# Edge and expert loop of a graph network layer: running sums first, message pieces between output copies

## The chip, the cores and the metric

The kernel runs on one core of a Trainium2 chip. A core has five engines that run their own instruction streams and meet at semaphores: TensorE (PE) multiplies matrices into PSUM, VectorE (DVE) and ScalarE (ACT) work element by element, GpSimd (POOL) here mostly issues gathers, and SyncE (SP) issues plain transfers. The metric is the device time of one execution in microseconds (us), lower being better. The kernel before took 2298.08 us, the median of three runs (2295.53 to 2299.83).

## The reference, cut to what matters

The whole program is four layers on 3,125 nodes with 256 features. The change lies in the second, a graph attention that scores a mixture of four experts. Its core is this (a softmax over the edges that arrive at a node needs the sum of the exponentials and the weighted sum of the messages):

```python
h = (x_flat @ W_gat).reshape(M, HEADS, NUM_EXPERTS)           # 4 heads x 4 experts
e = leaky_relu(a_src[src] + a_dst[dst], negative_slope=0.2)   # 32768 edges and self loops
ee = jnp.exp(e - e_max[dst])
denom = segment_sum(ee, dst)
agg = segment_sum(h[src] * (ee / denom[dst])[:, :, None], dst)
...                                                            # agg gives gates: top 2 of 4 experts
for ei in range(NUM_EXPERTS):
    hh = gelu(x @ W1[ei] + b1[ei])                             # 256 -> 512
    out = out + g[..., None] * (hh @ W2[ei] + b2[ei])          # 512 -> 256
```

The gates need the edges' sums, but the experts' outputs do not need the gates. So the kernel computes all four experts' ungated outputs in the same loop in which it works through the edges, and gates them afterwards.

## The kernel before, in words

**Tiling.** Nodes lie in 25 tiles of 128 (NT), handled in 5 groups of 5 tiles (NG, GT). The edges, sorted by destination tile, fill 280 slots of 128 edges, each slot belonging to one destination tile. The loop has 20 steps, a step n being one node group g and one expert e, and each step also handles 14 slots (STEP). The loop over groups is a hardware loop for the middle three, with its first and last passes written out.

**A step on PE.** First the *hidden phase* (L1466): four blocks of 128 hidden features, each eight matmul instructions into one half of PSUM tensor `ex_ps1`, and behind each block a quarter of the next step's *look-ups* (L1436), matmuls that fetch the destination nodes' values of the edges (`gat_gd`). Then the *output phase* (L1480): five node tiles, each eight matmul instructions into one of the two halves of `ex_ps2`, and behind each of the first four a quarter of this step's *slot sums* (L1449), which add up the messages of the 128 edges of a slot by destination node into `gat_acc`. Every message is split into three bf16 numbers (PARTS) that are multiplied one by one.

**ACT** runs the gelu of each hidden block (L1322), the exponential of the scores (L1326), and copies the source indices of a step's gathers (L1311). Gelu and exponential need different function tables, which a table load exchanges. **POOL** issues 14 gathers a step of source rows (L1304) once the indices are there. **SP** stores a step's outputs and loads a row of destination indices.

**A step on DVE**, in this order: messages from the exponentials (L1390, L1394), wait until PE has done the previous slot sums, split the messages into parts (L1398, L1401), add the previous step's 14 slot sums onto the running sums (L1376, after L1370 has loaded each slot's tile number), next step's one-hots (L1344), the operands of the look-ups of the step after that (L1349, L1351), five output copies that add the expert's bias (L1415), and the next step's scores (L1360 to L1364).

What sets the order are the semaphores. PE's slot sums wait for the parts (`s_mv`) and for the running sums (`s_add`), since both steps' slot sums use the same PSUM bank; output tile k+2 waits for output copy k (`s_ye`); the messages wait for the exponentials (`s_ee`), these for the scores (`s_ev`), and these for the look-ups (`s_gd`) and the gathered rows. `s_msg` tells ACT that the gathered rows have been read, so that the indices of step n+2 may be put out.

## Time and profile before

| | |
|---|---|
| median of three runs | 2298.08 us |
| the profiled execution | 2295.99 us, span of the profile 2294.2 us |
| mean granted TensorE clock | 0.806 |
| busy, share of the span | PE 75%, DVE 50%, POOL 50%, ACT 34% |

The span in 40 slices of 57.4 us; the loop lies in slices 15 to 25. A digit is the busy share in tenths, PEclk the granted TensorE clock in tenths:

```profile
PE   0557777777798748888888881379999889955998
PEld 0345444444444626666666660243343333323776
DVE  7766555555543433333333337755555555565434
ACT  0089988888243722222222223220000000003231
POOL 1577777777500047555555512247777777750000
PEclk9799999999999559988888885665555665556999
```

A busy share tells how much an engine had to do, and not whether others waited for it; for that the waits and the timeline of one step are read. "Idle before" in a row is the time in which the engine stood still ahead of that instruction, and the name behind the arrow is what ended it. A group of matmuls is written as one row; PE's instructions overlap, so a row's end can lie behind the next row's start.

### The profile page before, as it was taken

The numbers are of one execution on the slowest core, as the hardware profiler recorded it, in microseconds if no ns is written. First come the engines' busy times: TensorE is split into PE (matmuls) and PEld (weight loads), VectorE is DVE, ScalarE is ACT, GpSimd is POOL, SyncE is SP. The second block draws the span as 40 slices with busy tenths as digits, with TensorE's granted clock in tenths as the row PEclk, the third lists the DMA queues.
The fourth block names the chain that finished last, engine by engine and source line by source line (L and its number), as shares of the span: only waits on it lengthen the run. The fifth ranks groups of instructions, "written<-read, shape, count | busy, mean of one in ns | idle before, by whom it ended". The sixth has DMA issues, their size and how long they took to land. (4 is left out here: it accounts for less than half of the span.)

```text
span 2294.2 us, 30357 instructions
## 1 busy us (share of the span) xinstructions
PE 1718.3 (75%) x6936; PEld 1076.9 (47%) x6936; DVE 1158.1 (50%) x3350; ACT 790.8 (34%) x2190; POOL 1142.1 (50%) x1141
## 2 busy tenths in 40 slices
PE   0557777777798748888888881379999889955998
PEld 0345444444444626666666660243343333323776
DVE  7766555555543433333333337755555555565434
ACT  0089988888243722222222223220000000003231
POOL 1577777777500047555555512247777777750000
PEclk9799999999999559988888885665555665556999
DMA  4233333333300211111111115033333333321000
GB/s 138 63 106 105 105 104 104 105 105 104 83 2 0 84 33 47 45 47 53 52 45 45 45 26 240 30 97 105 105 105 104 105 105 105 105 60 46 12 23 22
DMA packets 89571, 172.92 MB, mean 75 GB/s; under 512 B 29879, under 2 KB 53032, under 8 KB 89512
## 3 DMA queue, kind: packets, MB, share of 16 engines
q0 software_dynamic: 49280, 113.04, 18.6%
q1 hardware_dynamic: 40232, 59.23, 7.5%
q8 instruction: 20, 0.33, 0.1%
q14 instruction: 39, 0.32, 0.0%
HBM read 148.59 MB, written 23.60 MB: 75 GB/s over the span
## 5 line engine op out<-in xcount | busy, mean ns | idle before, releaser
L774 POOL DMA_INDIRECT mp_rows<-rows_table,mp_idx x840 | 808.8, 963 | 326.7 <-issue 278.9
L823 PE MATMUL mp_ps<-mp_rows,mp_hot 128*128 128x257 f32 x1680 | 739.9, 544 | 213.6 <-DMA mp_rows<-rows_table,mp_idx 157.0
L823 PEld LDWEIGHTS mp_ps<-mp_rows,mp_hot 128*128 128x128 f32 x1680 | 338.6, 243 | 604.1 <-DMA mp_rows<-rows_table,mp_idx 400.5
L807 DVE TENSOR_TENSOR acc<-acc,mp_ps 128x257 f32 x840 | 355.4, 423 | 348.0 <-PE mp_ps L823 194.2
L1304 POOL DMA_INDIRECT gat_gs<-gat_src_table,gat_ix x280 | 291.9, 1043 | 233.5 <-ACT gat_ix L1311 152.0
L793 DVE TENSOR_SCALAR mp_hot<-iota,mp_drel 128x128 f32<-128x128 f32 x864 | 212.4, 307 | 125.0 <-issue 118.6
L1480 PE MATMUL ex_ps<-ex_w,ex_hh 128*128 128x256 f32 x800 | 242.0, 455 | 13.2 <-ACT ex_hh L1322 13.2
L749 ACT COPY mp_drel<-slot_dst 128x3 f32 (+1 forms) x280 | 52.1, 186 | 535.4 <-PE mp_ps L823 454.0
L1466 PE MATMUL ex_ps<-acc,H 128*128 (+1 forms) x640 | 194.6, 449 | 0.3 <-ACT ex_hh L1322 0.3
L1480 PEld LDWEIGHTS ex_ps<-ex_w,ex_hh 128*128 128x128 f32 x800 | 172.9, 228 | 40.9 <-issue 12.1
L1322 ACT ACTIVATE ex_hh<-ex_ps,ex_b 128x640 f32<-128x640 f32 x80 | 63.4, 793 | 353.7 <-PE ex_ps L1466 353.5
L666 ACT ACTIVATE es_dist<-iota_q,es_q_neg 128x280 f32<-128x280 f32 x260 | 135.0, 519 | 29.0 <-PE es_table L681 29.0
L681 PE MATMUL es_table<-es_cum,es_onehot 128*128 128x280 f32 x520 | 144.5, 401 | 0.0
L1466 PEld LDWEIGHTS ex_ps<-acc,H 128*128 128x128 f32 x640 | 119.4, 194 | 41.3 <-issue 2.4
L672 ACT ACTIVATE es_onehot<-es_span,es_key,es_key_neg 128x128 f32<-128x128 f32 x260 | 126.2, 486 | 20.6 <-issue 20.6
L1415 DVE TENSOR_TENSOR ex_yo<-ex_ps,ex_b 128x256 f32<-128x256 f32 x100 | 42.2, 423 | 144.3 <-PE ex_ps L1480 144.3
L1376 DVE TENSOR_TENSOR gat_sums<-gat_sums,gat_acc 128x20 f32 x280 | 49.0, 175 | 121.6 <-issue 121.6
L674 ACT ACTIVATE es_cum<-es_dist 128x280 f32<-128x280 f32 x260 | 109.2, 420 | 0.0
L681 PEld LDWEIGHTS es_table<-es_cum,es_onehot 128*128 128x128 f32 x520 | 99.1, 191 | 18.9
L668 ACT ACTIVATE es_span<-iota,es_r_neg 128x128 f32<-128x128 f32 x260 | 100.3, 386 | 0.0
L1892 PE MATMUL moe_ps<-moe_ht,moe_w 128*128 x320 | 88.8, 439 | 10.0 <-ACTq L1911 10.0
L1156 POOL PARTITION_ALL_REDUCE gat_gall<-gat_gmax x1 | 0.4, 390 | 186.3 <-DVE gat_gmax L1129 186.3
(375 smaller groups left out, 1682.2 us busy)
## 6 DMA issues: line engine op xcount, KB each, us to landing
mp_rows<-rows_table,mp_idx POOLq DMA_INDIRECT x840, 2.7
expert_outputs<-ex_yo SPq DMA_DIRECT2D x20, 640.0 KB, 3.0
gat_yst<-expert_outputs SPq DMA_DIRECT2D x4, 2560.0 KB, 23.6
gat_drow<-gat_dst_rows SPq DMA_DIRECT2D x20, 448.0 KB, 3.6
gat_gs<-gat_src_table,gat_ix POOLq DMA_INDIRECT x280, 2.4
rows_table<-H SPq DMA_DIRECT2D x5, 640.0 KB, 3.9
rows_table<-lin_out SPq DMA_DIRECT2D x5, 640.0 KB, 3.3
X<-in_x SPq DMA_DIRECT2D x1, 3072.0 KB
```

The lines of the kernel that those rows point to most:

```text
L666: nc.scalar.activation(self.dist[:, w + j, :], iota_q[:, :], ACT.Abs, bias=self.q_neg[:, bass.ds(n * SETS + j, 1)])
L668: nc.scalar.activation(self.span[:, w + j, :], iota[:, :], ACT.Abs, bias=self.r_neg[:, bass.ds(n * SETS + j, 1)])
L672: nc.scalar.activation(self.row_hot[:, z + j, :], self.span[:, w + j, :], ACT.Relu, bias=self.key[:, bass.ds(n * SETS + j, 1)], scale=self ...
L674: last = nc.scalar.activation(self.slot_hot[:, z + j, :], self.dist[:, w + j, :], ACT.Relu, bias=1.0, scale=-1.0)
L681: last = nc.tensor.matmul(self.table[:, 0:GSLOTS], self.row_hot[:, z + j, :], self.slot_hot[:, z + j, :], start=False, stop=False, skip_gr ...
L774: pool.indirect_dma_start(out=rows[:, k, 0:D], out_offset=None, in_=rows_d, in_offset=bass.IndirectOffsetOnAxis(ap=idx[:, k:k + 1], axis=0 ...
L793: last = nc.vector.tensor_scalar(hot[:, k, :], iota[:, :], drel[:, k:k + 1], None, ALU.is_equal)
L807: last = nc.vector.tensor_tensor(to, to, ps[:, (u % 2) * UNIT + k, 0:RW], ALU.add)
L823: last = nc.tensor.matmul(ps[:, (u % 2) * UNIT + k, 0:RW], hot[:, u * UNIT + k, :], rows[:, u * UNIT + k, :], start=True, stop=True)
L1304: pool.indirect_dma_start(out=gs[:, k, :], out_offset=None, in_=srct_d, in_offset=bass.IndirectOffsetOnAxis(ap=ix[:, k:k + 1], axis=0)).th ...
L1466: last = nc.tensor.matmul(p1[:, m % 2, n, 0:HN], w1[:, c, e, m * P:(m + 1) * P], HT[:, c, bass.ds(g * GN + n * HN, HN)], start=(c == 0), s ...
L1480: last = nc.tensor.matmul(p2[:, v % 2, 0:D], hh[:, c, k * P:(k + 1) * P], w2[:, c, e, :], start=(c == 0), stop=(c == KF - 1))
```

## The change

Only the order of the work and one buffer change; every sum is formed from the same terms.

- On DVE a step now begins with the running sums of the step before, then come the next step's scores, and then the output copies. Behind copy 0 stand the next step's one-hots, behind copy 1 the look-ups' operands, behind copy 2 the next step's messages and their first part, behind copy 3 the other two parts. The messages and parts of step 0 are made ahead of the loop.
- On ACT the exponential of the next step stands behind the step's last gelu, where that of the present step stood behind its first.
- The parts have two buffers, and the wait of the first part for PE's earlier slot sums is gone. The running sums' own wait for them stays.

```diff
-                parts = u("gat_parts", [P, STEP, PARTS, TW], bf16)
+                parts = u("gat_parts", [P, 2, STEP, PARTS, TW], bf16)
...
+                        def weights(e, n):
+                            act.wait_ge(s_ev, n + 1)
+                            nc.scalar.activation(ee[:, half(e), :], ev[:, half(e), :], ACT.Exp).then_inc(s_ee, 1)
...
+                        weights(0, 0)
...
-                                    if m == 0:
-                                        act.wait_ge(s_ev, g * NE + (e + 1))
-                                        nc.scalar.activation(ee[:, half(e), :], ev[:, half(e), :], ACT.Exp).then_inc(s_ee, 1)
                                     if m == 1 and not (final and e >= NE - 2):
-                                        act.wait_ge(s_msg, g * NE + (e + 1))
-                                        put(e, (g * NE + (e + 2)) * STEP)
+                                        act.wait_ge(s_msg, n + 1)
+                                        put(e, (n + 2) * STEP)
+                                if not (final and e == NE - 1):
+                                    weights(e + 1, n + 1)
...
+                        messages(0, 0)
+                        for q in range(PARTS):
+                            split(0, q)
...
-                                dve.wait_ge(s_ee, g * NE + (e + 1))
-                                V.tensor_tensor(
-                                    msg[:, :, 0:HK].rearrange("p t (h k) -> p t h k", k=NE),
...
-                                dve.wait_ge(s_mm, g * NE + (e + 1))
-                                for q in range(PARTS):
-                                    V.tensor_copy(parts[:, :, q, :], msg[:, :, :]).then_inc(s_mv, 1)
...
                                 if first and e == 0:
                                     dve.sem_inc(s_add, 1)
                                 else:
-                                    add_up(g * NE + (e - 1), g * NE + (e + 1))
-                                if not last_step:
-                                    one_hots(e + 1, g * NE + (e + 1))
-                                if not (final and e >= NE - 2):
-                                    dve.wait_ge(s_gd, g * NE + (e + 1))
-                                    lookups(e, g * NE + (e + 2), g * 32 + 16 * (e // 2 + 2))
-                                dve.wait_ge(s_free, g * NE + (e + 1))
+                                    add_up(n - 1, n + 1)
+                                if more:
+                                    scores(e + 1, n + 1, g * 32 + 16 * ((e + 1) // 2 + 1))
+                                dve.wait_ge(s_free, n + 1)
                                 for k in range(GT):
                                     dve.wait_ge(s_y, g * (NE * GT) + (e * GT + k + 2))
                                     V.tensor_tensor(yo[:, e % 2, k * D:(k + 1) * D], p2[:, (e * GT + k) % 2, 0:D], b2[:, e, :],
                                                     ALU.add).then_inc(s_ye, 1)
-                                if not last_step:
-                                    scores(e + 1, g * NE + (e + 1), g * 32 + 16 * ((e + 1) // 2 + 1))
+                                    if k == 0 and more:
+                                        one_hots(e + 1, n + 1)
+                                    if k == 1 and ahead:
+                                        dve.wait_ge(s_gd, n + 1)
+                                        lookups(e, n + 2, g * 32 + 16 * (e // 2 + 2))
+                                    if k == 2 and more:
+                                        messages(e + 1, n + 1)
+                                        split(e + 1, 0)
+                                    if k == 3 and more:
+                                        for q in range(1, PARTS):
+                                            split(e + 1, q)
...
-                                                            parts[:, k, part, :], start=(part == 0), stop=(part == PARTS - 1))
+                                                            parts[:, e % 2, k, part, :], start=(part == 0), stop=(part == PARTS - 1))
```

The new `messages` and `split` hold the lines that stood in the step before, `split(e, q)` being one round of the old loop over the parts, written to half `e % 2` of the buffer.

The order of DVE's instructions before, from the one-hots behind the running sums to the first output copy (an ISA row is a wait or register instruction, `ex_yo` the output copy, `gat_hot` the one-hots, `gat_hot_t` and `gat_td_now` the look-ups' operands):

```order
L1344 TENSOR_TENSOR gat_hot<-iota,gat_dlo 128x1792
L1349 ISA
L1349 COPY gat_td_now<-gat_td_slot 128x336
L1350 REGISTER_ALU
L1351 TENSOR_SCALAR gat_hot_t<-gat_drow,pidx 128x1792
L1414 REGISTER_ALU
L1415 TENSOR_TENSOR ex_yo<-ex_ps,ex_b 128x256
```

All of it stands ahead of the first output copy. Four copies on, DVE before at the end of the same step, from the last output copy to the next scores (`gat_ev`), messages (`gat_msg`) and first part (`gat_parts`):

```order
L1415 TENSOR_TENSOR ex_yo<-ex_ps,ex_b 128x256
L1360 TENSOR_TENSOR gat_ev<-gat_gs,gat_gd 128x56
L1362 SCALAR_TENSOR_TENSOR gat_ev<-gat_ev 128x56
L1364 TENSOR_TENSOR gat_ev<-gat_ev,gat_gd 128x56
L1390 TENSOR_TENSOR gat_msg<-gat_gs,gat_ee 128x14x16
L1394 COPY gat_msg<-gat_ee 128x14x4
L1398 CAST gat_parts<-gat_msg 128x14x20
```

Here no output copy stands between these rows. DVE in the changed kernel, from the last running sum of a step to its second output copy:

```order
L1382 TENSOR_TENSOR gat_sums<-gat_sums,gat_acc 128x20
L1366 TENSOR_TENSOR gat_ev<-gat_gs,gat_gd 128x56
L1368 SCALAR_TENSOR_TENSOR gat_ev<-gat_ev 128x56
L1370 TENSOR_TENSOR gat_ev<-gat_ev,gat_gd 128x56
L1425 TENSOR_TENSOR ex_yo<-ex_ps,ex_b 128x256
L1350 TENSOR_TENSOR gat_hot<-iota,gat_dlo 128x1792
L1425 TENSOR_TENSOR ex_yo<-ex_ps,ex_b 128x256
L1355 COPY gat_td_now<-gat_td_slot 128x336
L1357 TENSOR_SCALAR gat_hot_t<-gat_drow,pidx 128x1792
L1425 TENSOR_TENSOR ex_yo<-ex_ps,ex_b 128x256
```

The scores stand between the running sums and the first output copy now, and the one-hots behind that copy. DVE further on in such a step of the changed kernel, from its third output copy to its last:

```order
L1425 TENSOR_TENSOR ex_yo<-ex_ps,ex_b 128x256
L1389 TENSOR_TENSOR gat_msg<-gat_gs,gat_ee 128x14x16
L1393 COPY gat_msg<-gat_ee 128x14x4
L1398 CAST gat_parts<-gat_msg 128x14x20
L1401 TENSOR_TENSOR gat_msg<-gat_msg,gat_parts 128x280
L1424 REGISTER_ALU
L1425 TENSOR_TENSOR ex_yo<-ex_ps,ex_b 128x256
L1398 CAST gat_parts<-gat_msg 128x14x20
L1401 TENSOR_TENSOR gat_msg<-gat_msg,gat_parts 128x280
L1398 CAST gat_parts<-gat_msg 128x14x20
L1424 REGISTER_ALU
L1425 TENSOR_TENSOR ex_yo<-ex_ps,ex_b 128x256
```

What stood in one block ahead of the running sums stands between single output copies. ACT before, from a step's first gelu (`ex_hh`) to the indices for the gathers (`gat_ix`), with the exponential (`gat_ee`) between two table loads:

```order
L1322 ACTIVATE ex_hh<-ex_ps,ex_b 128x640
L1326 ACT_TABLE_LOAD
L1326 ACTIVATE gat_ee<-gat_ev 128x56
L1321 REGISTER_ALU
L1322 ACT_TABLE_LOAD
L1322 ACTIVATE ex_hh<-ex_ps,ex_b 128x640
L1311 ISA
L1311 COPY gat_ix<-gat_src 128x14
```

ACT in the changed kernel, from a step's last gelu to the next step's first:

```order
L1329 ACTIVATE ex_hh<-ex_ps,ex_b 128x640
L1316 ACT_TABLE_LOAD
L1316 ACTIVATE gat_ee<-gat_ev 128x56
L1326 REGISTER_ALU
L1328 REGISTER_ALU
L1329 ACT_TABLE_LOAD
L1329 ACTIVATE ex_hh<-ex_ps,ex_b 128x640
```

The exponential moved from behind the first gelu to behind the last; two table loads a step remain.

## Rows read from the trace of the kernel before

**Rows 1.** Waits from 835 to 1375 us: engine, line; for whom; total, times, longest (us)
```profile
PE gat_acc L1449 <- DVE gat_sums L1376: 67.1, 19, 4.5
```

**Rows 2.** Timeline of PE in one step: start, us, engine, line, operation, names, [idle <-releaser]
```profile
1012.88 0.47 PE L1436 MATMUL gat_gd<-gat_td_now,gat_hot_t 128*128 128x8 bf16 x12
1014.00 1.99 PE L1480 MATMUL ex_ps<-ex_w,ex_hh 128*128 128x256 f32 x8 [0.66 <-ACT ex_hh L1322]
1019.37 0.40 PE L1449 MATMUL gat_acc<-gat_parts,gat_hot 128*128 128x20 bf16 x9 [3.37 <-DVE gat_sums L1376]
1019.61 3.76 PE L1480 MATMUL ex_ps<-ex_w,ex_hh 128*128 128x256 f32 x8
...
1023.53 2.88 PE L1480 MATMUL ex_ps<-ex_w,ex_hh 128*128 128x256 f32 x8
```

**Rows 3.** Timeline of PE, the loop's first output phase and its last
```profile
860.33 1.99 PE L1480 MATMUL ex_ps<-ex_w,ex_hh 128*128 128x256 f32 x8 [0.67 <-ACT ex_hh L1322]
...
864.50 1.97 PE L1480 MATMUL ex_ps<-ex_w,ex_hh 128*128 128x256 f32 x8
...
870.46 2.32 PE L1466 MATMUL ex_ps<-acc,H 128*128 x8
...
881.24 1.99 PE L1480 MATMUL ex_ps<-ex_w,ex_hh 128*128 128x256 f32 x8 [0.66 <-ACT ex_hh L1322]
...
1366.43 2.00 PE L1480 MATMUL ex_ps<-ex_w,ex_hh 128*128 128x256 f32 x8 [0.88 <-ACT ex_hh L1322]
...
1380.36 1.97 PE L1480 MATMUL ex_ps<-ex_w,ex_hh 128*128 128x256 f32 x8
```

**Rows 4.** Busy us of each engine in two stretches, PEclk, DMA share, GB/s
```profile
860.30:870.40 10.10, 10.07 (x82) 8.72 (x83) 1.70 (x4) 0.00 (x0) 7.63 (x9) 1.00 0.10 10
1019.40:1026.50 7.10, 7.10 (x47) 5.64 (x47) 3.37 (x6) 0.00 (x0) 5.58 (x6) 0.58 0.05 6
```

**Rows 5.** Timeline of DVE, first and last of 14 running-sum adds
```profile
1011.73 0.17 DVE L1376 TENSOR_TENSOR gat_sums<-gat_sums,gat_acc 128x20 f32 x1 [1.04 <-issue]
...
1019.04 0.17 DVE L1376 TENSOR_TENSOR gat_sums<-gat_sums,gat_acc 128x20 f32 x1 [0.28 <-issue]
```

**Rows 6.** Timeline of ACT in the same step
```profile
1006.40 1.28 ACT L1326 ACT_TABLE_LOAD   x1
1007.69 0.25 ACT L1326 ACTIVATE gat_ee<-gat_ev 128x56 f32<-128x56 f32 x1
...
1009.95 0.19 ACT L1311 COPY gat_ix<-gat_src 128x14 int32 x1
```

**Rows 7.** Timeline of DVE in the loop's first step
```profile
848.41 0.21 DVE L1360 TENSOR_TENSOR gat_ev<-gat_gs,gat_gd 128x56 f32<-128x56 f32 x1 [13.58 <-DMA gat_gs<-gat_src_table,gat_ix]
...
849.59 0.39 DVE L1390 TENSOR_TENSOR gat_msg<-gat_gs,gat_ee 128x224 f32<-128x224 f32 x1 [0.39 <-ACT gat_ee L1326]
...
851.08 0.36 DVE L1398 CAST gat_parts<-gat_msg 128x280 bf16<-128x280 f32 x1
...
852.50 2.03 DVE L1344 TENSOR_TENSOR gat_hot<-iota,gat_dlo 128x1792 bf16<-128x1792 f32 x1
...
854.60 0.68 DVE L1351 TENSOR_SCALAR gat_hot_t<-gat_drow,pidx 128x1792 bf16<-128x1792 bf16 x1
862.43 0.43 DVE L1415 TENSOR_TENSOR ex_yo<-ex_ps,ex_b 128x256 f32<-128x256 f32 x1 [7.15 <-PE ex_ps L1480]
```

**Rows 8.** Timeline of POOL: gathers of the first steps and of a later one
```profile
845.93 0.94 POOL L1304 DMA_INDIRECT gat_gs<-gat_src_table,gat_ix  x1 [0.30 <-issue]
847.17 0.94 POOL L1304 DMA_INDIRECT gat_gs<-gat_src_table,gat_ix  x1 [0.30 <-issue]
...
864.43 0.94 POOL L1304 DMA_INDIRECT gat_gs<-gat_src_table,gat_ix  x1 [0.30 <-issue]
...
1010.94 0.94 POOL L1304 DMA_INDIRECT gat_gs<-gat_src_table,gat_ix  x1 [8.40 <-ACT gat_ix L1311]
...
1019.74 2.34 POOL L1304 DMA_INDIRECT gat_gs<-gat_src_table,gat_ix  x1 [0.30 <-issue]
```

More of the change, by code:

```diff
@@ L1315, in _ @@
                             put(e, e * STEP)
+                        weights(0, 0)
                         def group(g, final):
                             for e in range(NE):
+                                n = g * NE + e
                                 act.wait_ge(s_y, g * (NE * GT) + (e * GT + 1))
@@ L1377, in add_up, with messages, split @@
                             last.then_inc(s_add, 1)
+                        def messages(e, n):
+                            r = half(e)
+                            dve.wait_ge(s_ee, n + 1)
+                            V.tensor_tensor(
+                                msg[:, :, 0:HK].rearrange("p t (h k) -> p t h k", k=NE),
+                                gs[:, r, HEADS:TW].rearrange("p t (h k) -> p t h k", k=NE),
+                                ee[:, r, :].unsqueeze(3).to_broadcast([P, STEP, HEADS, NE]), ALU.mult).then_inc(s_msg, 1)
+                            V.tensor_copy(msg[:, :, HK:TW], ee[:, r, :])
+                            dve.drain()
+                        def split(e, q):
+                            V.tensor_copy(parts[:, e % 2, :, q, :], msg[:, :, :]).then_inc(s_mv, 1)
+                            dve.drain()
+                            if q + 1 < PARTS:
+                                V.tensor_tensor(msg[:, :, :], msg[:, :, :], parts[:, e % 2, :, q, :], ALU.subtract)
+                                dve.drain()
                         for e in range(2):
@@ L1382, in _ @@
                         scores(0, 0, 16)
+                        messages(0, 0)
+                        for q in range(PARTS):
+                            split(0, q)
                         def group(g, final, first=False):
                             for e in range(NE):
-                                r = half(e)
                                 n = g * NE + e
-                                last_step = final and e == NE - 1
-                                dve.wait_ge(s_ee, g * NE + (e + 1))
-                                V.tensor_tensor(
-                                    msg[:, :, 0:HK].rearrange("p t (h k) -> p t h k", k=NE),
-                                    gs[:, r, HEADS:TW].rearrange("p t (h k) -> p t h k", k=NE),
-                                    ee[:, r, :].unsqueeze(3).to_broadcast([P, STEP, HEADS, NE]), ALU.mult).then_inc(s_msg, 1)
-                                V.tensor_copy(msg[:, :, HK:TW], ee[:, r, :])
-                                dve.drain()
-                                dve.wait_ge(s_mm, g * NE + (e + 1))
-                                for q in range(PARTS):
-                                    V.tensor_copy(parts[:, :, q, :], msg[:, :, :]).then_inc(s_mv, 1)
-                                    dve.drain()
-                                    if q + 1 < PARTS:
-                                        V.tensor_tensor(msg[:, :, :], msg[:, :, :], parts[:, :, q, :], ALU.subtract)
-                                        dve.drain()
+                                more, ahead = not (final and e == NE - 1), not (final and e >= NE - 2)
                                 if first and e == 0:
```

## The prediction

> **What bounds the kernel now.** I read the page's slices first: between roughly 835 and 1,380 us TensorE (PE) is the busiest engine, yet its clock stands at 8 tenths while the neighbouring dense stretches show 9. The table of waits of that stretch names the reason: PE's slot sums waited 19 times for VectorE's (DVE's) running sums, 67.1 us in all, 4.5 us at the longest [rows 1]. There are 20 steps (5 node groups by 4 experts), so it is every step but the first. The reader should then follow one step on PE's timeline [rows 2]: the look-ups end at 1013.35, the first output tile's matmuls (L1480, call it copy 0) start at 1014.00 after 0.66 us for the last gelu, and the slot sums behind them start only at 1019.37, after 3.37 us of idling. Then the next output tile takes 3.76 us and the one after it 2.88 us, against 1.97 us for the same eight matmuls elsewhere [rows 3]. The windows view says why: the granted clock is 0.58 over 1019.4 to 1026.5 and 1.00 over 860.3 to 870.4 [rows 4], so after that idle time most of the work ran at 1.2 GHz and not 2.4 GHz.
>
> What PE waits for is a queue on DVE. It splits the messages into pieces, then adds up 14 slot sums, first at 1011.73, last at 1019.04 [rows 5], and PE may not overwrite the PSUM sums before that. Before those adds DVE stood still for the exponentials, which need a table load on ScalarE (ACT) of 1.28 us [rows 6].
>
> A step without the wait is in the trace: step 0 has nothing to add up. Its output phase runs from 860.33 to 870.46, 10.13 us at full clock, and its successor's hidden phase, slowed by nothing, brings the next output phase at 881.24 [rows 3]. So a clean step is 20.91 us, with the 0.66 us for the last gelu inside it. The other 18 intervals, 881.24 to 1366.43, take 485.19 us, 26.96 us each.
>
> **The change part by part.** *Adds first.* DVE now adds up step n-1 right behind step n-1's last output copy, beside PE's hidden phase. From a copy's end to the last add I take 1.04 us of idle plus 7.49 us (1011.73 to 1019.22), 8.5 us [rows 5]. The last copy ends about 0.6 us into the hidden phase (copy issued as the matmuls end, 0.43 us [rows 7]), so the adds end 9.1 us into it. PE needs them behind output tile 0, 10.78 + 2 = 12.8 us in. The wait of 67.1 us goes, with 3.7 us to spare. Nothing is computed less: 14 adds a step stay 14.
>
> *Scores* now stand behind the adds and wait for the look-ups, which end 0.65 us ahead of the output phase [rows 2]; they take 0.8 us (848.41 to 0.39 us ahead of 849.59 [rows 7]) and are done 0.2 us after the output phase has begun, while the first output copy is wanted 2.1 us into it. Cost nothing in a steady step. They also wait for their 14 gathered rows; POOL issued a whole set in 847.17 to 865.37, 18.2 us, with all of DVE's pieces running beside it [rows 8], and the set of step n+2 is released after the second gelu of step n, now without waiting for messages. From there, some 6 us into the hidden phase, 0.8 + 18.2 + 2.5 us (first gather behind its index copy, the set, landing) is 27.5 us; it is wanted 20.91 + 10.1 = 31.0 us in. Slack 3.5 us.
>
> *Exponential behind the last gelu.* It ends 1.28 + 0.25 us after that gelu [rows 6], 1.4 us into the output phase; the messages that read it start behind output copy 2, at 6.6 us. The 2 to 3 us that DVE used to wait for it vanish, but DVE had them in front of the adds, so this is part of the same gain. The gelu table comes back with the next step's first gelu. Its load stands ahead of that gelu's wait for PE, behind only the wait for the last output tile, so it lies beside the first hidden matmuls (2.4 us against 1.28). Were it behind them, the first gelu would end 2.4 + 1.28 + 0.8 = 4.5 us into the phase, and PE wants its buffer at 5.0: nothing either way, as a lower end, and 0 gained as the other.
>
> *Pieces between output copies.* Two output buffers: tile k+2 needs copy k. Relative to the output phase's start PE's tiles start at 0, 2.05, 4.17, 6.2 and 8.3, ending at 10.13 [rows 3]. DVE: copy 0 at 2.1 to 2.5; one-hots 2.03 us (its length at 852.50 [rows 7]), to 4.55; copy 1 to 5.0, wanted 6.2; look-ups' two operations 0.75 us (to 855.28, behind one-hots that end at 854.53), to 5.75; copy 2 at 6.2 to 6.6, wanted 8.3; messages and first piece 1.49 us (849.59 to 851.08), to 8.1; copy 3 at 8.2 to 8.65; the other pieces 1.42 us (851.08 to 852.50), to 10.1; copy 4 at 10.25 to 10.7. The tightest is copy 1, 1.2 us ahead. So I cost the spread at nothing; if that cover went, each late copy would cost its lateness plus the slow clock behind it, up to another 2.7 us a step.
>
> *Two buffers for the parts* remove the wait of the first cast for PE's previous sums; it is what allows pieces of n+1 to be written while PE sums step n. No instruction is added.
>
> One thing in the rows speaks against this. DVE's message pieces were done while POOL stood idle before 1010.94 and now lie where POOL issues gathers [rows 8]. A row shows one gather of 2.34 us instead of 0.94, at 1019.74, when DVE made the one-hots. But the set at 847.17 met every one of these operations and still took 18.2 us, so my sum has no term for it. The Trainium skill ("SBUF — State Buffer", section "SBUF: two separate sides") says that a VectorE operation in a two-port mode and a GpSimd operation lock each other out for a whole instruction, and that descriptors written by GpSimd then wait; by it the sum would be that of rival (a) below, not the one worked out here.
>
> *First step.* Here the new order costs. Scores of step 1 now stand ahead of output copy 0 of step 0, and step 1's gathers are still being issued: the last starts at 864.43 [rows 8]; by step 0's (score at 848.41, last gather 845.93, so 2.5 us) it lands at 866.9. Scores 0.8, copy 0 0.5: PE's third tile starts at 868.3, not 864.50 [rows 3], 3.8 us late, and then pays the slow clock as in rows 2: (3.76 - 1.97) + (2.88 - 1.97) = 2.7. Together 6.5 us lost once. The bounds are 0 (the wait vanishes if gathers land earlier) and 8.
>
> **The sum.** 18 intervals: 485.2 - 18 x 20.91 = 485.2 - 376.4 = 108.8 us gained. Last output phase: 1366.43 to its end at 1380.36 + 1.97 = 1382.33 is 15.9 us, clean 10.1: 5.8 gained. First step: 6.5 lost. The tail, the last add-up, stays. Net 108.1 us. The profiled execution took 2295.99 us (span 2294.2), so it would be 2187.9; the median of the runs is 2.1 us above that execution, so I forecast 2298.1 - 108.1 = 2190 us.
>
> **Rivals.** (a) *The stall moves to POOL.* DVE holds gathers up, and a set takes longer than the 20.9 us of a step. For it: rows 8's 2.34 us. Against: 18.2 us a set, 2.7 us free. All of DVE's moved operations in full, 0.4 + 0.2 + 3 x 0.3 + 2 x 0.45 = 2.4, with look-ups 0.9, one-hots 2.0 on 14 x 1.25 = 17.5, give 22.8 a set, 1.9 more a step; 18 x 1.9 = 34 us: 2224. This is what the Trainium skill's lock ("SBUF — State Buffer") would do if every piece met a gather.
>
> (b) *Copies come late.* DVE's pieces in the output phase run longer or start later than in rows 7, so PE waits 1 to 2 us at tile 3 each step, partly at the slower clock. For it: only 1.2 us of slack at copy 1, and loop ends where the wait for the adds was 4.5 us and not 3.4. With 1.5 us of wait and 1 us of slow clock on 19 steps, 47 us are given back: 2237.
>
> (c) *Slower than before.* DVE's work in the output phase (five copies 2.1, pieces 5.8, 7.9 us in all) stretches until a step exceeds the present 26.96 us. The place is between output copies 1 and 4, the price is DVE's total taking PE's place: the output phase has to exceed 10.1 + 6.05 = 16.2 us, so the operations must take twice their time. At 2.2 times, 17.4 us, plus 1.2 x 19 = 23 us: about 2320. Against it: the same operations show the same lengths with POOL active and idle.
>
> (d) *The reordering does not do what it says*: the slot sums still wait, say because the gathers or look-ups hold the scores and with them every copy. Then the old stall is bought back with another of the same size and the time is 2298, give or take 4.
>
> **How the numbers follow.** Forecast as worked out, within 2180 to 2202: 0.74. (a) 0.10, (b) 0.11, (c) 0.02, (d) 0.03. The low end, 2180, is the forecast without the loss of the first step and 3 us for what the clean step may still hide. The upper end must reach into (a) and (b): 2225. About 0.2 per cent (some 5 us) is what a measurement of this kernel tells from no change. Faster 0.95, same 0.03, slower 0.02.
>
> **What the changed profile would show.** Right: no PE row that waits for the running sums; output phases of 10.1 us with all tiles at 1.97; granted clock near 1.00 from about 877 us to the end of the loop, and the loop's last matmul near 1274; steps of 20.9 us; in step 0 a wait of nearly 4 us at the third output tile for an output copy, itself behind scores that waited for gathers. The last gelu's 0.66 us stay. (a) would show POOL with no waits for its indices and scores waiting for gathers in every step; (b) PE waiting for output copies at tile 3 or 4 and clocks below 1; (c) DVE near 100% busy. I am wrong if a steady step differs from 20.9 us by more than half a microsecond.

## The result and the profile after

The changed kernel takes 2189.27 us, the median of four runs (2185.98 to 2190.25), against 2296.81 us for the kernel before (four runs, 2294.39 to 2299.83). The ratio is 0.953, with a 95% interval of 0.951 to 0.955: 107.5 us less. The profiled execution took 2188.39 us, its span is 2186.4 us, and the mean granted clock is 0.830 where it was 0.806.

What answers to [rows 1], TensorE's waits from 835 to 1280 us (engine, line, for whom; us in total, times, longest):

```profile
PE ex_ps L1499 <- ACT ex_hh L1329: 13.2, 20, 0.9
PE gat_gd L1455 <- DVE gat_ev L1370: 10.6, 1, 10.6
PE ex_ps L1499 <- DVE ex_yo L1425: 3.1, 1, 3.1
```

The wait for VectorE's running sums, 67.1 us before, is gone. The last gelu of each step still costs 0.66 us, and there is one new wait, for an output copy, 3.1 us long. The wait of 10.6 us stands in the loop's first hidden phase, ahead of the first look-ups; the kernel before has it too, with 11.5 us.

What answers to [rows 2, 3], TensorE's timeline in the first steps and the last two (start, us, engine, line, operation, names, idle before it):

```profile
860.41 1.99 PE L1499 MATMUL ex_ps<-ex_w,ex_hh 128*128 128x256 f32 x8 [0.67 <-ACT ex_hh L1329]
...
867.80 3.62 PE L1499 MATMUL ex_ps<-ex_w,ex_hh 128*128 128x256 f32 x8 [3.07 <-DVE ex_yo L1425]
...
875.41 2.32 PE L1485 MATMUL ex_ps<-acc,H 128*128 x8
...
886.18 1.99 PE L1499 MATMUL ex_ps<-ex_w,ex_hh 128*128 128x256 f32 x8 [0.66 <-ACT ex_hh L1329]
...
907.09 1.99 PE L1499 MATMUL ex_ps<-ex_w,ex_hh 128*128 128x256 f32 x8 [0.66 <-ACT ex_hh L1329]
...
1261.64 1.99 PE L1499 MATMUL ex_ps<-ex_w,ex_hh 128*128 128x256 f32 x8 [0.88 <-ACT ex_hh L1329]
...
1269.97 1.97 PE L1499 MATMUL ex_ps<-ex_w,ex_hh 128*128 128x256 f32 x8
```

Output phases begin at 886.18 and 907.09, 20.91 us apart. In between every tile takes its full-speed time. The tile at 867.80 is the one behind the new wait, in step 0; it takes 3.62 us, the next one 1.97 us. The last interval is 20.14 us (the phase before began at 1241.50). The loop's last matmul ends at 1269.97 + 1.97 = 1271.94 us, where it ended at 1382.33 [rows 3]: 110.4 us earlier, from a start of the first output phase that differs by 0.08 us.

What answers to [rows 4], the windows view of the steady stretch (busy us of PE, PEld, DVE, ACT, POOL, granted clock, DMA share, GB/s):

```profile
877.00:1274.00 397.00, 382.36 (x2917) 298.64 (x2915) 188.62 (x595) 112.50 (x147) 251.70 (x244) 1.00 0.24 59
```

TensorE is busy for 382 of 397 us at a granted clock of 1.00, its level of 2.4 GHz. In the kernel before, the granted clock of the same part of the loop, 877 to 1375 us, is 0.89.

What answers to [rows 5, 7], VectorE in step 0 and around a later hidden phase, which begins at 896.32:

```profile
866.62 0.21 DVE L1366 TENSOR_TENSOR gat_ev<-gat_gs,gat_gd 128x56 f32<-128x56 f32 x1 [13.80 <-DMA gat_gs<-gat_src_table,gat_ix]
...
896.52 0.42 DVE L1425 TENSOR_TENSOR ex_yo<-ex_ps,ex_b 128x256 f32<-128x256 f32 x1 [0.55 <-PE ex_ps L1499]
...
904.76 0.18 DVE L1382 TENSOR_TENSOR gat_sums<-gat_sums,gat_acc 128x20 f32 x1 [0.27 <-issue]
906.47 0.21 DVE L1366 TENSOR_TENSOR gat_ev<-gat_gs,gat_gd 128x56 f32<-128x56 f32 x1 [1.53 <-PE gat_gd L1455]
```

The first row is step 1's scores, which waited 13.80 us for gathered rows with output copy 0 queued behind them. The other three are an ordinary step: output copy 4 at 896.52, last running sum ended at 904.94 (8.6 us into the hidden phase), scores at 906.47, when the look-ups were there.

What answers to [rows 6], the exponential on ScalarE: it runs from 887.37 to 887.62, and so ends 1.4 us into the output phase that begins at 886.18.

The end of a pass of the hardware loop is not ordinary. All engines, from the hidden phase that begins there:

```profile
1021.80 2.32 PE L1485 MATMUL ex_ps<-acc,H 128*128 x8
...
1026.03 0.17 DVE L1382 TENSOR_TENSOR gat_sums<-gat_sums,gat_acc 128x20 f32 x1 [3.60 <-issue]
...
1033.70 0.18 DVE L1382 TENSOR_TENSOR gat_sums<-gat_sums,gat_acc 128x20 f32 x1 [0.28 <-issue]
...
1034.41 0.38 PE L1468 MATMUL gat_acc<-gat_parts,gat_hot 128*128 128x20 bf16 x9
...
1034.58 0.21 DVE L1366 TENSOR_TENSOR gat_ev<-gat_gs,gat_gd 128x56 f32<-128x56 f32 x1 [0.70 <-issue]
...
1035.31 0.42 DVE L1425 TENSOR_TENSOR ex_yo<-ex_ps,ex_b 128x256 f32<-128x256 f32 x1
...
1035.65 2.02 DVE L1350 TENSOR_TENSOR gat_hot<-iota,gat_dlo 128x1792 bf16<-128x1792 f32 x1
...
1035.79 2.70 POOL L1304 DMA_INDIRECT gat_gs<-gat_src_table,gat_ix  x1 [0.30 <-issue]
```

VectorE stands still for 3.60 us ahead of its first running sum, so that the last one ends at 1033.88, and the slot sums that need it are due at 1034.41.

What answers to [rows 8], POOL's gathers, one set of 14 and the next set's first:

```profile
923.72 0.94 POOL L1304 DMA_INDIRECT gat_gs<-gat_src_table,gat_ix  x1 [2.61 <-ACT gat_ix L1311]
...
931.22 2.06 POOL L1304 DMA_INDIRECT gat_gs<-gat_src_table,gat_ix  x1 [0.30 <-issue]
...
941.08 0.94 POOL L1304 DMA_INDIRECT gat_gs<-gat_src_table,gat_ix  x1 [0.30 <-issue]
944.64 0.94 POOL L1304 DMA_INDIRECT gat_gs<-gat_src_table,gat_ix  x1 [2.62 <-ACT gat_ix L1311]
```

A set takes 923.72 to 942.02, 18.3 us, one gather in it lengthened from 0.94 to 2.06 us, where VectorE makes the one-hots; then POOL waits 2.6 us for indices.

### The profile page after: what moved, and what is told of

Its sections match the earlier page's. It is cut to its first block and busy times, and to the rows that moved or that the text cites. A ratio compares the mean times of both kernels' runs of the same rounds, so it can differ in the third digit from the quotient of the medians.

```text
span 2186.4 us, 30364 instructions
## 1 busy us (share of the span) xinstructions
PE 1657.9 (76%) x6936; PEld 1043.5 (48%) x6936; DVE 1157.3 (53%) x3350; ACT 785.3 (36%) x2185; POOL 1140.4 (52%) x1141
## 5 line engine op out<-in xcount | busy, mean ns | idle before, releaser
L823 PE MATMUL mp_ps<-mp_rows,mp_hot 128*128 128x257 f32 x1680 | 724.8, 534 | 237.8 <-DMA mp_rows<-rows_table,mp_idx 179.6
L823 PEld LDWEIGHTS mp_ps<-mp_rows,mp_hot 128*128 128x128 f32 x1680 | 333.0, 239 | 619.4 <-DMA mp_rows<-rows_table,mp_idx 407.7
L1499 PE MATMUL ex_ps<-ex_w,ex_hh 128*128 128x256 f32 x800 | 199.3, 392 | 16.3 <-ACT ex_hh L1329 13.2
L1499 PEld LDWEIGHTS ex_ps<-ex_w,ex_hh 128*128 128x128 f32 x800 | 144.9, 191 | 34.6 <-issue 12.1
L1329 ACT ACTIVATE ex_hh<-ex_ps,ex_b 128x640 f32<-128x640 f32 x80 | 63.5, 793 | 107.5 <-PE ex_ps L1485 107.4
L1924 PE MATMUL moe_ps<-moe_w,moe_hh 128*128 128x256 f32 x400 | 87.6, 380 | 4.8 <-ACT moe_hh L1937 4.8
```

The source lines that it names most:

```text
L823: last = nc.tensor.matmul(ps[:, (u % 2) * UNIT + k, 0:RW], hot[:, u * UNIT + k, :], rows[:, u * UNIT + k, :], start=True, stop=True)
L1499: last = nc.tensor.matmul(p2[:, v % 2, 0:D], hh[:, c, k * P:(k + 1) * P], w2[:, c, e, :], start=(c == 0), stop=(c == KF - 1))
L1924: last = nc.tensor.matmul(p2[:, k % 4, 0:D], hh[:, e, c, k * P:(k + 1) * P], w2[:, e, c, :], start=(e == 0 and c == 0), stop=(e == 1 and c ...
```

## The experiments

**The clock apart from the idle time.** On the kernel before, TensorE computes output tile 1 twice more while it would wait:

```diff
                                     last.then_inc(s_y, 1)
+                                    if k == 0:
+                                        pe.wait_ge(s_ye, g * (NE * GT) + v + 1)
+                                        for _ in range(2):
+                                            for c in range(KF):
+                                                nc.tensor.matmul(p2[:, (v + 1) % 2, 0:D], hh[:, c, P:2 * P], w2[:, c, e, :],
+                                                                 start=(c == 0), stop=(c == KF - 1))
```

> The kernel before, with useless matmuls where TensorE stands still: behind output tile 0 of every step it computes tile 1 twice more (16 matmul instructions, 2 x 1.81 = 3.6 us by the clean tile's pitch) before it waits for the running sums. Nothing on VectorE changes. It tells the idle time apart from the slow clock. Theory (the slow clock follows from the idle time): the 3.4 us wait is filled, the clock stays at 1.00 over tiles 1 and 2, and each of 19 steps saves the 2.7 us that the slow tiles cost, less 0.2 us of surplus filler; step 0, which had no wait, pays 3.6 us. 2297 - 19 x 2.5 + 3.6 = about 2253 us; where a loop end made the wait 4.5 us, 1 us of it stays. Rival (the clock falls for another reason, such as the phase of the loop, and the filler is only added): tiles 1 and 2 still take 3.8 and 2.9 us, and the time is 2297 + 19 x 0.2 + 3.6, about 2304 us.

Measured: 2266.98 us, ratio 0.988 (0.986 to 0.990), 28 us less than before with more to compute. TensorE's timeline in one step (L1487 is the filler):

```profile
1010.63 1.99 PE L1480 MATMUL ex_ps<-ex_w,ex_hh 128*128 128x256 f32 x8 [0.66 <-ACT ex_hh L1322]
1012.46 3.62 PE L1487 MATMUL ex_ps<-ex_w,ex_hh 128*128 128x256 f32 x16
...
1016.21 1.97 PE L1480 MATMUL ex_ps<-ex_w,ex_hh 128*128 128x256 f32 x8
...
1018.97 1.99 PE L1480 MATMUL ex_ps<-ex_w,ex_hh 128*128 128x256 f32 x8 [0.49 <-DVE ex_yo L1415]
...
1035.79 1.99 PE L1480 MATMUL ex_ps<-ex_w,ex_hh 128*128 128x256 f32 x8 [0.66 <-ACT ex_hh L1322]
```

The idle 3.4 us are filled, and the tile that took 3.76 us takes 1.97. A step is 25.16 us (1010.63 to 1035.79) instead of about 27.2. The sum I wrote down missed by 14 us. Half of it is a wait that I had not listed: with the second tile at full speed, the third wants output copy 0 before VectorE has made it, 0.49 us here and 7.3 us in the 15 steps that have it. Another 3.9 us are waits for running sums that the filler does not cover, 7 times, 1.2 us at the longest; I had foreseen those at the loop ends and put no price on them. What the experiment was for stands: the slow tiles follow from the standing still. Kept busy in the wait, TensorE stayed at its upper level, a granted clock of 1.00 from 877 to 1340 us.

**The early adds alone.** On the kernel before, one move on VectorE:

```diff
                                 last_step = final and e == NE - 1
+                                if first and e == 0:
+                                    dve.sem_inc(s_add, 1)
+                                else:
+                                    add_up(g * NE + (e - 1), g * NE + (e + 1))
                                 dve.wait_ge(s_ee, g * NE + (e + 1))
...
-                                if first and e == 0:
-                                    dve.sem_inc(s_add, 1)
-                                else:
-                                    add_up(g * NE + (e - 1), g * NE + (e + 1))
```

> The kernel before with one edit: VectorE adds the previous step's slot sums at the head of a step, ahead of the messages. Exponential, one parts buffer, and the order one-hots, look-ups' operands, output copies, scores stay. Theory (both the early adds and the later placing of the pieces are needed): the adds end 10.3 us into the hidden phase, messages and parts 13.1 us, so the slot sums wait about 0.6 us; one-hots and look-ups' operands then hold output copy 0 until 16.4 us, where TensorE's third tile wants it at 14.95, so it waits about 1.5 us. A step takes 23 to 25 us, the more if the short idle times slow the clock: 2225 to 2255 us. Rival (the early adds are the whole gain): within 5 us of the changed kernel, or under it by the first step's loss: 2184 to 2192 us. Second rival (the adds must also be out of the way of the parts, and nothing is gained by moving them): above 2285 us.

Measured: 2252.54 us, ratio 0.981 (0.979 to 0.983). The time lies in the stated range, but not for the stated reason. The timeline of all engines shows another queue:

```profile
1030.91 0.39 DVE L1394 TENSOR_TENSOR gat_msg<-gat_gs,gat_ee 128x224 f32<-128x224 f32 x1
...
1031.42 0.20 ACT L1311 COPY gat_ix<-gat_src 128x14 int32 x1 [4.50 <-DVE gat_msg L1394]
...
1033.13 3.60 PE L1480 MATMUL ex_ps<-ex_w,ex_hh 128*128 128x256 f32 x8 [2.87 <-ACT ex_hh L1322]
```

The messages now stand behind the running sums and are made at 1030.91. ScalarE's copy of the gather indices waits for them, 4.50 us, and the step's last two gelus stand behind that copy. TensorE's output phase waits 2.87 us for a gelu, where it waited 0.66, and its first tile takes 3.60 us. TensorE waited 53.7 us for gelus in the loop, 13.2 before. I had followed VectorE's queue and not ScalarE's.

**The early adds, with the index copy out of the way.** The same kernel, the index copy behind the last gelu:

```diff
-                                    if m == 1 and not (final and e >= NE - 2):
+                                    if m == KF - 1 and not (final and e >= NE - 2):
                                         act.wait_ge(s_msg, g * NE + (e + 1))
```

> The kernel with the early adds alone, with one more edit: ScalarE copies the indices of the gathers behind the last gelu and not behind the second. In the kernel with the early adds that copy waited 4.5 us for the messages, two gelus queued behind it, and TensorE waited 53.7 us for gelus. Theory (that queue was what cost the early adds their gain): the wait for gelus falls back to 0.66 us a step; parts are then 0.5 to 0.9 us late for the slot sums and output copy 0 about 1.5 us late for the third tile, with some slow clock behind it: a step of 23 to 24.5 us, 2215 to 2245 us. Rival (the queue only hid another wait of the same size): TensorE waits for parts or copies as long as before, and the time stays at 2250 us or more.

Measured: 2222.89 us, ratio 0.968 (0.966 to 0.969). TensorE's timeline over a step:

```profile
1021.02 0.39 PE L1449 MATMUL gat_acc<-gat_parts,gat_hot 128*128 128x20 bf16 x9 [0.85 <-DVE gat_parts L1402]
...
1024.32 1.99 PE L1480 MATMUL ex_ps<-ex_w,ex_hh 128*128 128x256 f32 x8 [0.80 <-DVE ex_yo L1415]
...
1047.52 0.41 PE L1449 MATMUL gat_acc<-gat_parts,gat_hot 128*128 128x20 bf16 x9 [4.44 <-DVE gat_parts L1402]
```

The wait for gelus is back to 0.66 us. What is left in an ordinary step are the two short waits that were expected: 0.85 us for the parts, 0.80 us for output copy 0. Such a step is 22.9 us (output phases begin at 1018.18 and 1041.09), and the granted clock is 0.99 from 877 to 1300 us. The last row is the first of the two loop ends, where the parts come 4.4 us late, a slow tile of 3.47 us follows and the step takes 27.0 us; that was not expected. So two thirds of the 107 us (75 us) come from adding early and keeping ScalarE's queue free. The last 34 us come from what else the change does: in the changed kernel, with messages and parts made a step ahead and laid between output copies, none of these waits is left. No run tells apart what each of its other pieces (the scores' place, the exponential's place, the spreading) gives of the 34 us.

**The spreading undone.** The changed kernel, all pieces in one block ahead of output copy 0. These lines are added, and the ones behind copies 0 to 3 go:

```diff
+                                if more:
+                                    one_hots(e + 1, n + 1)
+                                if ahead:
+                                    lookups(e, n + 2, g * 32 + 16 * (e // 2 + 2))
+                                if more:
+                                    messages(e + 1, n + 1)
+                                    for q in range(PARTS):
+                                        split(e + 1, q)
                                 dve.wait_ge(s_free, n + 1)
                                 for k in range(GT):
```

> The changed kernel with the spreading undone: one-hots, look-ups' operands, messages and all parts stand in one block ahead of output copy 0, behind the scores. Theory (the spreading is what keeps output copies in time): the block runs from 0.2 to about 6.1 us of the output phase, copy 0 ends at 6.5, TensorE's third tile wants it at 4.2 and waits 2.3 us, and then computes a tile at half clock, 1.6 us more, as in step 0 of the changed kernel. 19 steps x 3.9 = 75 us, and some 3 us in step 0: about 2267 us. If the clock holds, 2235. Rival (VectorE is not near its limit, so the order among copies does not matter): within 5 us of the changed kernel, 2185 to 2195.

Measured: 2270.97 us, ratio 0.988 (0.985 to 0.990), 82 us more than the changed kernel; 78 had been expected, most of it for the reason given. TensorE's third tile waits for an output copy:

```profile
1023.90 1.99 PE L1496 MATMUL ex_ps<-ex_w,ex_hh 128*128 128x256 f32 x8 [1.96 <-DVE ex_yo L1433]
...
1047.67 3.78 PE L1496 MATMUL ex_ps<-ex_w,ex_hh 128*128 128x256 f32 x8 [2.70 <-DVE ex_yo L1433]
...
1128.22 3.21 PE L1496 MATMUL ex_ps<-ex_w,ex_hh 128*128 128x256 f32 x8 [1.95 <-DVE ex_yo L1433]
```

The waits for copies are 53.2 us in all, 19 times: 8.2 us in step 0, 4.7 us at each loop end, and 1.1 to 2.7 us elsewhere. The changed kernel has 3.1 us of them. Most of the rest of the 82 us is slow clock, and it varies. Of the eight idle times of 1.92 to 2.00 us, two were followed by a tile at full speed (1.99 us behind 1.96) and six by a slow one (3.21 us behind 1.95); one of 2.70 us was followed by two slow tiles (3.78 and 3.06 us).

**One buffer for the parts.** The changed kernel, the parts in one buffer and this wait:

```diff
                                         messages(e + 1, n + 1)
+                                        dve.wait_ge(s_mm, n + 2)
                                         split(e + 1, 0)
```

> The changed kernel with one buffer for the parts, and a wait of VectorE for TensorE's slot sums of the running step ahead of the first part. Theory (the second buffer is worth next to nothing here): TensorE's last quarter of slot sums ends 8.5 us into the output phase, so parts and output copies 3 and 4 come about 1.2 us later, copy 4 wanted by nobody soon; the adds end 1.2 us later, which 17 steps cover, and at the two loop ends, where they have 0.5 us to spare, the slot sums wait 0.7 us. 0 to 5 us more than the changed kernel: 2189 to 2194. Rival (the buffer is what lets the pieces go between the copies): TensorE waits for the parts or the copies in every step, 1 us or more each, and the clock falls: 2210 us or more.

Measured: 2190.20 us, ratio 0.954 (0.952 to 0.956), which cannot be told from the changed kernel's 0.953. VectorE waits 27.9 us in 19 steps, and TensorE notices it only at the two loop ends, as here in its timeline:

```profile
1038.48 0.38 PE L1469 MATMUL gat_acc<-gat_parts,gat_hot 128*128 128x20 bf16 x9 [0.90 <-DVE gat_sums L1382]
```

So the second buffer, taken by itself, gives nothing that can be measured. The first part can wait for TensorE's slot sums where the change has put it.

**The first step.** The changed kernel, in step 0 alone the scores behind output copy 1:

```diff
+                                late = first and e == 0
-                                if more:
+                                if more and not late:
                                     scores(e + 1, n + 1, g * 32 + 16 * ((e + 1) // 2 + 1))
...
+                                    if k == 1 and late:
+                                        scores(e + 1, n + 1, g * 32 + 16 * ((e + 1) // 2 + 1))
```

> The changed kernel, in step 0 alone the scores of step 1 stand behind output copy 1 and the look-ups' operands, where every other step has them ahead of output copy 0. Theory (TensorE's 3.1 us of idling in step 0 and one slow tile behind it come from scores that wait for gathers ahead of output copy 0): the scores still wait until 866.6 us, but output copies 0 and 1 are made by then and TensorE's fifth tile wants copy 2 only at 868.7; the output phase of step 0 takes 10.1 us again and the time falls by 4.9 us, to 2184. Rival (the lateness is only pushed on to the next tile or to step 1): copy 2 or the messages come late, and the time stays within 2 us of 2189.

Measured: 2185.08 us, ratio 0.951 (0.950 to 0.952). Step 0's output phase takes 10.1 us again, but part of the lateness is pushed on, as the rival had it. TensorE's timeline in step 1:

```profile
887.78 1.99 PE L1502 MATMUL ex_ps<-ex_w,ex_hh 128*128 128x256 f32 x8 [1.74 <-DVE ex_yo L1426]
```

And VectorE's, just ahead of it:

```profile
886.61 0.21 DVE L1366 TENSOR_TENSOR gat_ev<-gat_gs,gat_gd 128x56 f32<-128x56 f32 x1 [5.91 <-DMA gat_gs<-gat_src_table,gat_ix]
```

The scores of step 2 wait 5.91 us for gathers, as POOL is still at work on its first three sets. Of 4.9 us won, 2.1 us are lost a step later, 1.74 us of it in this wait: that interval is 23.04 us long (output phases at 881.73 and 904.77) where an ordinary one is 20.91. The medians differ by 4.2 us, with intervals that overlap.

**Filling the last idle time.** The changed kernel, with all look-ups behind the last hidden block:

```diff
-                                    if not last_step:
-                                        if m == 0:
-                                            pe.wait_ge(s_hot, g * NE + (e + 2))
-                                            pe.wait_ge(s_ev, g * NE + (e + 1))
-                                        dst_values(e + 1, share(STEP, m))
+                                if not last_step:
+                                    pe.wait_ge(s_hot, g * NE + (e + 2))
+                                    pe.wait_ge(s_ev, g * NE + (e + 1))
+                                    dst_values(e + 1, range(STEP))
```

> The changed kernel with all 14 slots' look-ups behind the last hidden block, where a quarter stood behind each of the four. The 0.66 us that TensorE waits for the last gelu in each of 20 steps would be filled. Theory (TensorE is the bound now, and its only idle time is that wait): in the last step, which has no look-ups, the output phase began 10.0 us after the hidden phase; with 42 look-up matmuls of about 1.1 us behind the blocks it begins at 10.2 to 10.3, and not at 10.78, so 0.5 us x 19 = 9.5 us are saved, and in step 0, whose second block waited for the scores, up to 2 us: about 2178 us. Rival (VectorE cannot take it: the scores come 0.6 us later and the running sums have only 0.5 us to spare at the loop ends): waits for the sums or the copies come back, and the time is 2185 us or more.

Measured: 2172.86 us, ratio 0.946 (0.945 to 0.947), 16 us less than the changed kernel. TensorE's timeline from one output phase to the next:

```profile
1005.11 1.99 PE L1498 MATMUL ex_ps<-ex_w,ex_hh 128*128 128x256 f32 x8
...
1015.24 8.78 PE L1485 MATMUL ex_ps<-acc,H 128*128 x32
1023.85 1.24 PE L1455 MATMUL gat_gd<-gat_td_now,gat_hot_t 128*128 128x8 bf16 x42
1024.98 1.99 PE L1498 MATMUL ex_ps<-ex_w,ex_hh 128*128 128x256 f32 x8
1027.61 0.38 PE L1468 MATMUL gat_acc<-gat_parts,gat_hot 128*128 128x20 bf16 x9 [0.63 <-DVE gat_sums L1382]
```

And in step 0:

```profile
868.03 3.78 PE L1498 MATMUL ex_ps<-ex_w,ex_hh 128*128 128x256 f32 x8 [4.25 <-DVE ex_yo L1425]
```

The wait for the last gelu is gone. A step takes 19.87 us (1005.11 to 1024.98), 1.04 us less than 20.91, where I had expected 0.5. The four hidden blocks in a row end 8.6 us after they began (1015.24 to 1023.85). So the output phase begins 9.74 us after the hidden phase, where I had put 10.2 to 10.3: the quarters between the blocks had cost more than their own matmuls. The row at 1027.61 is the slot sums' wait at a loop end, 0.63 us (0.71 at the other), so the rival has its place, though not its price. Step 0, where I had expected up to 2 us more, gets worse: its output phase starts earlier, waits 4.25 us instead of 3.07 for the copy behind the late gathers, and lasts 16.7 us instead of 15.0. So the whole gain is 16 us and not 19 times 1.04.

**Both.** The two edits together:

> Both edits of the two kernels beside it: in step 0 the scores behind output copy 1, and all look-ups behind the last hidden block. Theory: the two savings add, 4.9 + 11 us: about 2173 us, under both kernels. Rival (in step 0 the earlier output phase only waits longer for the gathers, so the two overlap): 2178 us or more.

Measured: 2170.88 us, ratio 0.945 (0.944 to 0.946). This is 126 us below the kernel before and 18 below the changed one, but only 2 us below the look-ups' edit by itself, which the intervals do not part. In step 0 TensorE again waits for the copy behind the late gathers, at its fifth tile:

```profile
870.47 2.00 PE L1501 MATMUL ex_ps<-ex_w,ex_hh 128*128 128x256 f32 x8 [1.44 <-DVE ex_yo L1426]
```

**The hardware loop.** The kernel with the look-ups' edit, its loop over the middle groups written out on VectorE:

```diff
-                        with dve.Fori(1, NG - 1) as g:
-                            group(g, False)
+                        for g in range(1, NG - 1):
+                            group(g, False)
```

> The kernel with all look-ups behind the last hidden block, and on VectorE alone the hardware loop over the middle three node groups written out three times. It asks whether the 3.5 to 3.7 us in which VectorE stands still ahead of the first running sum, twice in the loop, come from the hardware loop's way back to its start. Theory (they do): no idle time ahead of a running sum is over 1.5 us, TensorE's two waits for running sums (1.3 us in all) vanish, and the time is 0 to 3 us less than the same kernel with the loop, 2170 to 2173. Rival (the time goes into fetching new instructions, loop or not): idle times of 3 us stay or become more, since every group's code is now new, and the time is the same or more, 2173 to 2180.

VectorE's timeline with the loop, at the end of a pass:

```profile
1019.60 0.18 DVE L1382 TENSOR_TENSOR gat_sums<-gat_sums,gat_acc 128x20 f32 x1 [3.73 <-issue]
```

VectorE's waits with the loop written out, from 835 to 1275 us (total, times, longest):

```profile
DVE gat_sums L1382 <- issue: 113.5, 280, 1.3
```

Measured: 2170.34 us, ratio 0.945 (0.944 to 0.947). The longest idle time ahead of a running sum falls from 3.8 to 1.3 us, the total from 123.5 to 113.5, and TensorE's waits for running sums vanish. The time is not told apart from the 2172.86 us with the loop, since only 1.3 us hung on it.

## Why the prediction came out, and which steps missed

- **The clean step, 20.91 us.** It was read off step 0 and its successor [rows 3] and came back to the hundredth. It held because nothing else was late in such a step: POOL has 2.6 us free a step, VectorE waits for look-ups ahead of its scores, and the granted clock is 1.00.
- **The wait and the slow clock.** 67.1 us of waiting and some 50 us of slow tiles were in the 108.8 + 5.8. The filler shows that the second follows from the first.
- **Adds, with 3.7 us to spare.** This step missed. In an ordinary step they end 8.6 us into the hidden phase, better than the 9.1 I took. At the two ends of the hardware loop's passes they end at 12.1, and 0.5 us is left. I took the 1.04 us of [rows 5] for every step, although the wait of 4.5 us in [rows 1] hinted at the loop ends. With a longer body or a shorter hidden phase this would have cost: it did, 0.6 to 0.9 us each time, with one buffer and with the look-ups moved.
- **Scores, and the exponential behind the last gelu.** In an ordinary step as forecast. At the loop ends the scores come at 1034.58, 2.0 us into the output phase, and not at about its start; output copy 0 is made in time still, at 1035.31.
- **Spread pieces.** The places of the five copies held. I priced the loss of that cover as each late copy's lateness and up to 2.7 us of slow clock a step, and the block of pieces measured 82 us for 19 steps, 4.3 a step on average, 2.8 of it lateness, with step 0 and the loop ends far above the rest.
- **Two buffers.** I said that the second buffer is what allows the pieces of the next step to be written while TensorE sums. It allows it, but the one-buffer kernel shows that this is not needed at the place where the pieces now lie.
- **The first step, 6.5 us.** The mechanism was right, the size was off: 4.9 us, as 875.41 stands against 860.41 + 10.13. The tile was 3.2 us late and not 3.8, and one tile ran slow, 1.65 us, where I had put two, 2.7 us.
- **The rest of the difference.** The last interval has no look-ups and takes 20.14 us and not 20.91, 0.8 us that I left out. The loop thus gained 110.5 us and not 108.1. Behind the loop the span is longer by 2.6 us (911.9 to 914.5), in parts of the program that the change does not touch. In the traces of the nine other kernels, which share these parts, they take 910.4 to 914.1 us, so they differ by as much without the change; why, stays open. The two errors have opposite signs, and a forecast of 2190 against 2189.27 looks better than its steps are: that part of it is luck.
- **Rival (a), POOL.** The lengthened gather is there at 1035.79, 2.70 us, but a set still takes 18.3 us. The Trainium skill ("SBUF — State Buffer", section "SBUF: two separate sides") says that GpSimd and a VectorE operation in a two-port mode, or one with two inputs in SBUF where the GpSimd operation reads SBUF, hold each other off: the one that starts first keeps the other out for its whole instruction. That fits the single gather, which reads its indices in SBUF while the one-hots, begun 0.14 us earlier, read two tensors there: it ends at 1038.49, 0.8 us behind them (1035.65 + 2.02 = 1037.67). But the casts and copies of 0.2 to 0.5 us, which might by it have met a gather each, left the set's total as it was.

## What to carry to other kernels

Where one step of a loop happens to run without the wait that a change removes, its period is a good forecast of the step after the change, here to the hundredth; then walk through each engine's queue and note how much every instruction has to spare, at the ends of loop passes too. Moving work earlier on one engine makes what stands behind it later: the early adds alone, 43 us, lost over 40% of the 75 us that they give with ScalarE's queue free, to a 0.2 us copy of indices that waited for messages. And once an idle time is gone, look for independent work to put into the next one: look-ups moved behind the last hidden block gave 16 us more.

## What the runs showed of the hardware

Where its hardware loop jumps back, VectorE stood still for 3.5 to 3.9 us ahead of its first running sum in the changed kernel and its variants (4.7 to 5.0 us in the two kernels that have the early adds without the rest), against about 0.45 us in the middle of a pass; written out, the same instructions show 1.3 us at most.

And a short idle time brought the slow clock in some cases only. Over the loops of all eleven traces, an idle time of TensorE of 0.8 to 1.7 us at the start of an output phase or inside it was never followed by a slow tile, one of 1.9 to 2.1 us in 7 of 11 cases, one of 2.4 to 2.64 us in 7 of 8, and one of 2.65 us or more in every case, for one tile or for two.
